# Down phase of a fused attention and FFN kernel in another order, with maxima over 1024 columns

### What does this kernel compute?

```python
xn = _layernorm(x)
# attention: 8 heads of 64, queries and keys are the same projection, rotary with scales
qk, v = split(layernorm(xn) @ w_qkv.T)                 # 1024 -> 2 x 512
sim = einsum('bwie,bwje->bwij', rotate(qk), rotate(look_around(qk)))   # 128 x 384
attn = softmax(where(mask, NEG, sim))
y1 = einsum('bwij,bwje->bwie', attn, look_around(v)) @ w_out.T
# feed-forward: 1024 -> 4096 -> 1024
def bitlinear(x, w):
    s = 127 / max(abs(x), over a row)
    return (round(x * s) / s) @ ternary(w).T
y2 = bitlinear(silu(bitlinear(xn, w_gate)) * bitlinear(xn, w_up), w_down)
return x + y1 + y2
```

### What does the change do?

Nothing is computed differently but the row maximum of the product of gate and up: from step 3 on it is taken over 1024 columns at a time, in four instructions instead of eight. Everything else is order. TensorE runs the values products from the middle of the down phase on, with runs of down products between them. SyncE's queue takes all transposes of exponentials ahead of the pieces of rows, the first four ahead of the transpose of the next input, and the last piece after the second half of attention. ScalarE does the exponentials of heads 0 to 5 ahead of the first piece and 6 and 7 ahead of the second. VectorE works on the next input (normalise, quantise_x) one chunk earlier, takes the moments of block t + 2 in chunk 6 instead of late in the down phase, and reads banks ahead of the scale chain and the pieces.

```diff
--- before.py
+++ after.py
@@ -551,29 +551,28 @@
                         load_pair_residual(t - 1)
                 if t + 2 < NT:
                     load_x(t + 2)
+                for h in range(4):
+                    turn_exp(tp, h)
                 if t < NT - 1:
                     turn_xq(t + 1)
-                for h in range(5):
+                for h in range(4, 7):
                     turn_exp(tp, h)
-                if t < NT:
-                    turn_piece(t, 0)
-                turn_exp(tp, 5)
-                if t < NT:
-                    turn_piece(t, 1)
-                turn_exp(tp, 6)
-                turn_exp(tp, 7)
                 if t > 4 and t % 2 == 0:
                     store_quarter(t - 3, "P5", 0, 1)
                 if t == NT:
                     load_pair_residual(NT - 1)
+                turn_exp(tp, 7)
+                if t < NT:
+                    turn_piece(t, 0)
+                    turn_piece(t, 1)
                 turn_attn(tp, 0)
                 if t + 1 < NT:
                     turn_q(t + 1)
                 if t > 4 and t % 2 == 0:
                     store_quarter(t - 2, "Z", 1, 1)
+                turn_attn(tp, 1)
                 if t < NT:
                     turn_piece(t, 2)
-                turn_attn(tp, 1)
                 if t == 4:
                     store_y(2)
                 elif t > 4 and t % 2:
@@ -860,28 +859,28 @@
                 e.wait_ge(Vr, read(p, "P1"))
                 run(0, piece(p, "s2"), t2, 0, 8, stop=True).then_inc(Td, 1)
                 scores(tp, 6)
-                run(1, rest16["a"], rest_r, 8, 16)
+                run(1, rest16["a"], rest_r, 8, 12)
                 scores(tp, 7)
+                values(tp, 0)
+                run(1, rest16["a"], rest_r, 12, 16)
+                values(tp, 1)
                 e.wait_ge(Vr, read(p, "P6"))
                 run(0, piece(p, "a0"), t3, 0, 8, stop=True).then_inc(Td, 1)
+                values(tp, 2)
                 add_attention(1, a, 1).then_inc(Td, 1)
+                values(tp, 3)
                 if t + 1 < NT:
                     project(t + 1, 0)
-                values(tp, 0)
+                values(tp, 4)
                 e.wait_ge(Vr, read(p, "P7"))
                 run(0, piece(p, "a1"), t4, 0, 8).then_inc(Td, 1)
-                values(tp, 1)
+                values(tp, 5)
                 run(0, rest16["a"], rest_l, 0, 4)
-                values(tp, 2)
-                run(0, rest16["a"], rest_l, 4, 8)
-                values(tp, 3)
-                run(0, rest16["a"], rest_l, 8, 12)
-                values(tp, 4)
-                run(0, rest16["a"], rest_l, 12, 16)
-                values(tp, 5)
+                values(tp, 6)
+                run(0, rest16["a"], rest_l, 4, 10)
+                values(tp, 7)
+                run(0, rest16["a"], rest_l, 10, 16)
                 add_attention(0, a, 0).then_inc(Td, 1)
-                values(tp, 6)
-                values(tp, 7)
                 if t + 1 < NT:
                     project(t + 1, 1)
 
@@ -904,24 +903,25 @@
                 e.wait_ge(Vr, read(p, "P5"))
                 run(0, piece(p, "s2"), b22, 0, 8).then_inc(Td, 1)
                 scores(tp, 6)
-                run(0, rest16["b"], rest_r, 0, 8)
+                values(tp, 0)
+                run(0, rest16["b"], rest_r, 0, 6)
                 scores(tp, 7)
-                run(0, rest16["b"], rest_r, 8, 16)
+                values(tp, 1)
+                run(0, rest16["b"], rest_r, 6, 11)
+                values(tp, 2)
+                run(0, rest16["b"], rest_r, 11, 16)
+                values(tp, 3)
                 add_attention(0, b, 1).then_inc(Td, 1)
                 if t + 1 < NT:
                     project(t + 1, 0)
-                values(tp, 0)
+                values(tp, 4)
                 run(1, rest16["b"], rest_l, 4, 8)
-                values(tp, 1)
-                values(tp, 2)
+                values(tp, 5)
                 run(1, rest16["b"], rest_l, 8, 12)
-                values(tp, 3)
-                values(tp, 4)
+                values(tp, 6)
                 run(1, rest16["b"], rest_l, 12, 16)
-                values(tp, 5)
+                values(tp, 7)
                 add_attention(1, b, 0).then_inc(Td, 1)
-                values(tp, 6)
-                values(tp, 7)
                 if t + 1 < NT:
                     project(t + 1, 1)
 
@@ -1221,17 +1221,16 @@
                         decode_h(2, n)
                     if t < NT:
                         silu(t, n)
-                        if n == 5 and t < NT - 1:
+                        if n == 4 and t < NT - 1:
                             decode_xq(t + 1)
-                for h in range(5):
+                for h in range(6):
                     soften(tp, h)
                 if t < NT:
                     decode_piece(t, 0)
-                soften(tp, 5)
+                soften(tp, 6)
+                soften(tp, 7)
                 if t < NT:
                     decode_piece(t, 1)
-                soften(tp, 6)
-                soften(tp, 7)
                 if t < NT:
                     decode_piece(t, 2)
                 if t + 1 < NT:
@@ -1439,10 +1438,17 @@
                 chained(e.tensor_reduce(out=hst[t % 4][:, n:n + 1], in_=h_sb[:, n * 512:(n + 1) * 512],
                                         axis=AX.X, op=OP.max, apply_absolute_value=True))
 
+            def pair_max(t, n):
+                e.wait_ge(Vp, 8 * t + n + 1)
+                chained(e.tensor_reduce(out=hst[t % 4][:, n // 2:n // 2 + 1],
+                                        in_=h_sb[:, (n - 1) * 512:(n + 1) * 512],
+                                        axis=AX.X, op=OP.max, apply_absolute_value=True))
+
             def h_scale(t):
                 hs = hst[t % 4]
                 settle()
-                chained(e.tensor_reduce(out=hs[:, 8:9], in_=hs[:, 0:8], axis=AX.X, op=OP.max))
+                chained(e.tensor_reduce(out=hs[:, 8:9], in_=hs[:, 0:8 if t < 3 else 4], axis=AX.X,
+                                        op=OP.max))
                 settle()
                 chained(e.tensor_scalar(out=hs[:, 9:10], in0=hs[:, 8:9], scalar1=1e-5,
                                         scalar2=1.0 / 127.0, op0=OP.max, op1=OP.mult))
@@ -1735,69 +1741,71 @@
                         row_max(tp, n - 5)
                     if t < NT:
                         product(t, n)
-                        if n:
-                            chunk_max(t, n - 1)
+                        if n in (2, 4, 6):
+                            pair_max(t, n - 1)
                         if n == 0 and t < NT - 1:
                             refine(t + 1)
                             normalise_twice(t + 1)
                         if n == 1:
+                            turn_keys(t)
                             if t > 4 and t % 2:
                                 combine(pair_of(t - 2), 0)
                             elif t > 4:
                                 combine(pair_of(t - 3), 3)
-                        if n == 2:
-                            turn_keys(t)
+                        if n == 2 and t < NT - 1:
+                            normalise(t + 1)
+                        if n == 3:
+                            if t < NT - 1:
+                                quantise_x(t + 1)
                             if t > 4 and t % 2:
                                 combine(pair_of(t - 2), 1)
-                        if n == 3 and t < NT - 1:
-                            normalise(t + 1)
-                        if n == 4 and t < NT - 1:
-                            quantise_x(t + 1)
-                        if n == 5 and t > 4 and t % 2:
+                        if n == 4 and t > 4 and t % 2:
                             combine(pair_of(t - 2), 2)
+                        if n == 6 and t + 2 < NT:
+                            moments(t + 2)
+                            variance(t + 2)
                 if t == NT:
                     combine(N_PAIRS - 1, 3)
+                first, second = t > 4 and t % 2, t > 4 and t % 2 == 0
+                p = pair_of(t - 2) if t % 2 else pair_of(t - 3)
                 row_max(tp, 3)
-                if t > 4 and t % 2:
-                    read_bank(pair_of(t - 2), "P1", 0, 1, 0)
+                if first:
+                    read_bank(p, "P1", 0, 1, 0)
+                if second:
+                    read_bank(p, "P5", 0, 0, 1)
+                row_max(tp, 4)
                 if t < NT:
-                    chunk_max(t, 7)
+                    pair_max(t, 7)
                     h_scale(t)
                     down_scales(t)
-                row_max(tp, 4)
-                if t > 4 and t % 2 == 0:
-                    read_bank(pair_of(t - 3), "P5", 0, 0, 1)
+                row_max(tp, 5)
+                if first:
+                    read_bank(p, "P6", 0, 1, 1)
                 if t < NT:
                     quantise_piece(t, 0)
-                if t > 4 and t % 2:
```

(33 more changed lines are left out.)

### What does the profiler show before the change?

The page is one execution under the profiler, slowest core; times in us unless marked ns, Lnnn a source line. Parts: engine busy times, 40 slices in busy tenths (PEclk is TensorE's granted clock), DMA queues, the critical chain, the costliest instruction groups (busy, mean ns, idle before and its releaser), DMA issues.

```text
span 3752.0 us, 56266 instructions; the slowest of 8 cores (3737.0 to 3752.0 us)
## 1 busy us (share of the span) xinstructions
PE 3258.4 (87%) x16520; PEld 1497.6 (40%) x16646; DVE 2541.8 (68%) x4875; ACT 1361.3 (36%) x1796; POOL 86.1 (2%) x73
## 2 busy tenths in 40 slices
PE   1476798999899998999999999998999999899898
PEld 0132344444444444444444444444444444444444
DVE  4575776776676676677667667766766776676674
ACT  6673333333332333333333333333333333333332
POOL 2111100000000000000000000000000000000000
PEclk9797899999999999999999999999999999999999
DMA  9783334333333433333333333333333333333323
GB/s 301 233 222 103 73 72 88 79 83 81 74 70 85 89 72 82 88 69 75 86 88 72 82 83 72 73 86 88 76 83 82 73 72 82 89 74 83 80 66 78
DMA packets 766314, 347.89 MB, mean 93 GB/s; under 512 B 722753, under 2 KB 722882, under 8 KB 763714
## 3 DMA queue, kind: packets, MB, share of 16 engines
q1 hardware_dynamic: 754290, 276.13, 33.1%
q0 software_dynamic: 11728, 68.16, 5.7%
HBM read 135.47 MB, written 33.55 MB: 45 GB/s over the span
## 4 chain that ended last, share of the span: by engine, by line
PE 69%; SPq 10%; DMA 8%; issue 5%; DVE 5%; ACT 2%; DVEq 0%; POOL 0%; ACTq 0%; POOLq 0%
PE pF L745 23%; PE pF L757 22%; PE pF L833 12%; PE pS L699 7%; SPq L461 6%; DMA expT<-exp 4%; SPq L452 4%; PE pS L776 2%; PE pF L842 1%; DVE hst L1439 1%; DMA xqT<-rows_b 1%; DMA wd<-wgT 1%; PE pF L792 1%; DVE pS L1523 1%; DVE xr L1505 1%
## 5 line engine op out<-in xcount | busy, mean ns | idle before, releaser
L745 PE MATMUL pF<-wg,xqT 128*128 128x512 fp8e4 x4032 | 980.6, 387 | 11.7 <-ACT gsb L1142 11.5
L757 PE MATMUL pF<-wu,xqT 128*128 128x512 fp8e4 x4032 | 955.8, 380 | 14.9 <-DVE h_sb L1433 8.0
L1142 ACT ACTIVATE gsb<-pF,xst 128x512 f32<-128x512 f32 x510 | 350.2, 687 | 1008.8 <-PE pF L745 979.6
L1433 DVE SCALAR_TENSOR_TENSOR h_sb<-pF,xst,gsb 128x512 f32<-128x512 f32 x504 | 376.8, 748 | 445.3 <-PE pF L757 227.3
L745 PEld LDWEIGHTS pF<-wg,xqT 128*128 128x128 bf16 x4032 | 403.6, 100 | 520.5 <-issue 71.9
L757 PEld LDWEIGHTS pF<-wu,xqT 128*128 128x128 bf16 x4032 | 384.7, 98 | 436.6 <-issue 21.4
L1077 ACT ACTIVATE exp<-pS,nmax 128x384 bf16<-128x384 f32 (+1 forms) x512 | 280.8, 574 | 383.1 <-DVE nmax L1527 374.4
L833 PE MATMUL pF<-wd,hqT 128*128 128x512 fp8e4 x1440 | 349.3, 379 | 28.6 <-DVE xr L1505 28.6
L792 PE MATMUL pF<-vaug,expT 128*128 128x65 bf16 x1504 | 129.2, 199 | 254.0 <-DMA expT<-exp 253.9
L1439 DVE TENSOR_REDUCE hst<-h_sb 128x1 f32<-128x512 f32 x512 | 345.9, 676 | 0.2 <-DVE wu L1300 0.2
L1527 DVE TENSOR_REDUCE nmax<-pS 128x1 f32<-128x384 f32 (+1 forms) x512 | 281.3, 549 | 54.7 <-DVE pS L1519 0.5
(11 more groups left out here) (187 smaller groups left out, 2763.3 us busy)
## 6 DMA issues: line engine op xcount, KB each, us to landing
xb<-x SPq DMA_DIRECT2D x64, 512.0 KB, 3.6
xr<-x SPq DMA_DIRECT2D x64, 512.0 KB, 4.4
y<-xr SPq DMA_DIRECT2D x122, 256.0 KB, 2.3
wd<-wdT POOLq DMA_DIRECT2D x12, 1024.0 KB, 9.7
wide<-wgT POOLq DMA_DIRECT2D x5, 2048.0 KB, 26.4
wide<-wuT POOLq DMA_DIRECT2D x5, 2048.0 KB, 21.9
small<-wdT POOLq DMA_DIRECT2D x16, 512.0 KB, 5.7
expT<-exp SPq DMA_TRANSPOSE x512, 2.3
```

The source lines that it names most:

```text
L745: mm = e.matmul(out=bank(2 * n + 2), lhsT=xqT[x_buffer(t)][:, k * 128:(k + 1) * 128], rhs=wg_sb[:, k, n * 512:(n + 1) * 512], start=(k == ...
L757: mm = e.matmul(out=bank(2 * n + 3), lhsT=xqT[x_buffer(t)][:, k * 128:(k + 1) * 128], rhs=wu_sb[:, k, n * 512:(n + 1) * 512], start=(k == ...
L1142: e.activation(out=g_sb[n % 2][:], in_=source, func=AF.Silu, scale=xst[t % 3][:, 25:26]).then_inc(Ss, 1)
L1433: e.scalar_tensor_tensor(out=h_sb[:, n * 512:(n + 1) * 512], in0=source, scalar=xst[t % 3][:, 26:27], in1=g_sb[n % 2][:], op0=OP.mult, op1 ...
```

### How long did it take before?

| what | before |
| --- | --- |
| median of 3 runs | 3869.79 us |
| lowest and highest | 3750.33 and 4046.06 us |
| the profiled execution's own time | 3753.5 us |
| its span, slowest core | 3752.0 us |
| spans of the eight cores | 3737.0 to 3752.0 us |
| TensorE busy, share of the span | 87% |
| VectorE busy | 68% |
| ScalarE busy | 36% |
| mean busy share of the DMA engines in the steady part | 0.3 to 0.4 |
| chain that ended last | TensorE 69%, SyncE queue 10%, DMA 8%, VectorE 5% |
| granted TensorE clock, mean of a core | 0.943 to 0.948 |

### Faster or slower?

New time over old: 0.8964, so faster.

| what | before | after |
| --- | --- | --- |
| median of all runs by then | 3830.66 us (4 runs) | 3380.07 us (4 runs) |
| lowest and highest | 3750.33 and 4046.06 us | 3378.35 and 3382.12 us |
| the profiled execution's own time | 3753.5 us | 3378.35 us |
| its span, slowest core | 3752.0 us | 3376.8 us |
| TensorE, VectorE, ScalarE busy | 87%, 68%, 36% | 93%, 74%, 40% |

The ratio of after to before is 0.8964, 95% interval 0.8880 to 0.9048.

A forecast was written before the change was run, and what follows sets the result against it. TensorE was taken to bound the kernel: 8.6 us idle plus 3 us clock minus 2.5 us new waits, 9 us a pair, 30 pairs, 270 us off 3753.5, giving 3480 us, between 3390 and 3620.

The forecast's parts named there:

- The main cause: Down phase: with four buffers, transpose h + 4 waits for values h; values 0 some 7 us earlier hides the pauses.
- The idle time that goes: TensorE's pauses, mostly before values products in the down phase: 8.6 us a pair of blocks, taken as saved.
- 2.5 us of new waits: New TensorE waits on P1, P5 and the last product, taken as 1 to 3 us a pair, 2.5 in the sum.
- moments and variance in the last chunks: About 2.2 us of VectorE, now ahead of the last row maximum and last product, which had only 1.27 us of slack.
- The clock: Granted clock 0.70 in one down-phase stretch, worth 4.2 us a pair, 3 counted; without pauses it should stay at 1.00.
- low clock that would fall on idle time: Part of the clock's 4.2 us a pair fell on idle time, so only 3 us were counted.
- Reading P5 ahead of the scale chain: VectorE's earlier read of P5 removes most of TensorE's other wait, for bank reads: 13.4 us over 1000 us before.
- The maxima over 1024 columns: Four pair maxima instead of eight chunk maxima save at most 1 us of VectorE a block, off the path.
- the queue only as a help: In the down phase, all eight transposes of exponentials go ahead of the pieces; no separate size was given.

### Why the forecast had the cause right and the size too small

The kernel went from 3753.5 to 3378.4 us, 375 us less. The forecast was 3480 us, 273 us less, with 3390 us as its low end; 3380 lies 10 us below that.

**The main cause, shown.** Four buffers hold the transposed exponentials, and the transpose of head h + 4 waits until the values product of head h has read its buffer. Before, values 0 ran at the end of the down phase, 14.3 us into it, and heads 4 to 7 then came one by one to a TensorE that had nothing else left: 7.6 us of waiting in each pair of blocks. With seven buffers and every order left as it was, the kernel took 3399.8 us and the wait was 0.03 us a pair. With the new order of TensorE alone, in which values 0 runs in the middle of the phase, it took 3431.0 us and the wait was 1.1 us. With the whole change it took 3380 us and the wait was 0.2 us. An earlier reader or a longer ring each removes most of the wait by itself.

**The idle time that goes: right in kind, its replacement oversized.** The forecast took 8.6 us of idle TensorE a pair away and put 2.5 us of new waits back, net 6.1 us. Measured over 2000 us, the waits for exponentials and for VectorE were 165.3 us in 18.18 pairs, 9.1 us a pair, and are 17.6 us in 20.51 pairs, 0.9 us a pair, net 8.2 us. The idle time was sized 0.5 us too low, from one stretch; the step that failed is the 2.5 us, 1.6 us too high: moments and variance in the last chunks, about 2.2 us of VectorE (1.9 us in the trace of the kernel after), were said to press on the last product of gate and up and on the reads of banks. The last product cost TensorE 1.3 us in all 20.51 pairs, and the waits for reads of banks fell from 27.8 to 12.0 us. In one down phase of the kernel after VectorE was busy 16.47 of 18.94 us and kept up.

**The clock: undersized.** 3 us a pair were counted. A pair went from 110.0 to 97.5 us, 12.5 us less; 8.2 us of that are waits, so 4.3 us are left, and the clock rose from 0.96 to 1.00, which is 4.4 us of 110.0. Nothing else in TensorE's work changed, so this remainder is put down to the clock, within the two digits of the profile; 5.3 us of short pauses of the kernel before, 0.3 us a pair, which are in no named wait, are still in it. The forecast took 1.2 us off for low clock that would fall on idle time, yet the low clock also reached beyond the down phase from which it was read. The kernel before, in short stretches:

```profile
2442.40:2445.30 2.90, 1.11 (x7) 0.41 (x7) 2.60 (x5) 0.00 (x0) 0.00 (x0) 0.97 0.65 124
2445.30:2449.70 4.40, 2.35 (x10) 0.80 (x10) 1.48 (x5) 0.41 (x2) 0.00 (x0) 0.50 0.66 139
2449.70:2453.60 3.90, 3.57 (x11) 1.50 (x13) 1.33 (x3) 0.00 (x0) 0.00 (x0) 0.50 0.70 180
2453.60:2456.00 2.40, 2.40 (x8) 0.88 (x7) 0.69 (x1) 0.00 (x0) 0.00 (x0) 0.63 1.13 214
```

The columns are length, busy PE, PEld, DVE, ACT, POOL, then granted clock and DMA share. TensorE is busy 1.11 of 2.90 us, then the clock stands at 0.50, which is 1.2 GHz, and it stays there through 3.90 us in which TensorE is busy again for 3.57, and into the next gate phase. The Trainium skill, page TensorE: Matmul & The Clock Gate, section "What's actually happening", says that the slow level is the default and that activity releases it; by that rule a gap can cost twice, once as idle time and once as slow work behind it, and the trace agrees, with 3.57 us of work at 0.50.

**The sum.** Net waits 8.2 and clock 4.3 make 12.5 us a pair, against 6.1 and 3, 9.1, in the forecast. Times the 30 pairs in which the new order acts that is 375 us against 273: both sized terms were too small. Only the maxima, below, were a term that the sum had left at nothing.

**Reading P5 ahead of the scale chain.** That VectorE reads this bank of PSUM ahead of the scale chain was said to remove most of the other wait, that for reads of banks. It went from 1.5 to 0.6 us a pair, somewhat more than half. With the order of TensorE alone it stayed at 1.5 us, and with everything but the order of TensorE it was 0.8 us. So this part belongs to the new order on VectorE, as said, though the read of P5 was not moved by itself.

**The maxima over 1024 columns: wrong sign.** They were said to save VectorE at most 1 us a block, off the path, and so to do nothing. With eight maxima over 512 columns put back the kernel took 3363.4 us, 16.7 us less than the 3380.1 us with four over 1024, and the 95% intervals of the two ratios to before, 0.8948 to 0.8979 and, from a second set of executions on another chip, 0.8990 to 0.9078, don't touch. TensorE waits 0.43 us a pair with eight and 0.86 with four; times 30 pairs that is 13 of the 17 us. One maximum over 1024 columns holds VectorE for 1.21 us, one over 512 for 0.68 us. That the longer hold makes what stands behind it late is my reading; which instruction behind it costs was not isolated. So the whole change is the order's gain less this.

**The orders depend on each other.** All of the change but TensorE's order took 3557.7 us, and the whole change with the old queue took 3505.2 us, 127 us more than with the new one. Each is one execution. In the latter the transpose of exponential 6 stood behind piece 1, which ScalarE now forms after that exponential; it was ready at 2037.81 and issued at 2042.24, and values 6 waited 1.75 us for it. The forecast spoke of the queue only as a help; by this timeline it is a condition of the new ScalarE order.

### What carries over to other kernels?

When a consumer waits for a DMA, look at what that DMA waited for: here it was a buffer whose reader stood late in the program of the very engine that then waited, and either three more buffers or an earlier reader was worth 322 to 354 us of 3753. When TensorE has gaps, count its idle time and, apart from it, the time at the lower clock up to where it rises again, over the whole steady part and not in one stretch. And an in-order queue must follow the order in which its sources become ready; move the producers and the queue together.

### What did the runs show of the hardware?

The lower clock didn't need one long pause: between 2442.40 and 2445.30 us, just before it stood at 0.50, TensorE was idle in pieces (1.11 us busy of 2.90). With the old order of TensorE in the kernel after, single waits reached 3.7 us and waits of 3.9 us a pair remained, but five stretches of 400 us showed a clock of 0.98 to 1.00; in the kernel before, with waits of 7.6 us a pair, it was 0.96. So between these two kernels the loss by the clock grew faster than the idle time did.

With all eight cores at work and TensorE busy for 1974.92 of 2000 us, the granted clock of the slowest core was 1.00, which is 2.4 GHz. The Trainium skill, page TensorE: Matmul & The Clock Gate, section "Seeing it yourself", says that a peak-current limiter takes a die to 13/16 of the clock when three of its cores run dense matmuls. The profiled execution doesn't show it, so that lower clock doesn't come with every load of this kind, and in this execution more work per time on TensorE was not paid back by a lower clock.
